# GRU stack: the input rows of batches 2 to 7 are normalised by GpSimd instead of ScalarE

### What is the reference?

```python
def _mingru(x, Wz, bz, Wh, bh):
    z = sigmoid(einsum('bsi,hi->bsh', x, Wz) + bz)
    h_tilde = tanh(einsum('bsi,hi->bsh', x, Wh) + bh)
    a = clip(1.0 - z, 1e-8, 1.0 - 1e-8)
    return linear_scan(a, z * h_tilde)          # h[t] = a[t] h[t-1] + z h_tilde

def _stack(x, ...):                             # 4 layers
    h = x
    for i in range(4):
        h_new = _mingru(h, Wz[i], bz[i], Wh[i], bh[i])
        if i > 0:
            h_new = h_new + h
        h = layernorm(h_new, gamma, beta)
    return h

def reference(x, ctx, cond, ...):               # x, ctx: (8, 512, 512), cond: (8, 512)
    # the stack runs forward and on the flipped sequence; here Wz = Wh = ctx, bz = bh = cond
    h = concatenate([stack(layernorm(x)), flip(stack(flip(layernorm(x))))], -1)
    x = x + einsum('bsi,hi->bsh', h, fusion_W) + fusion_b
    h = gelu(einsum('btd,hd->bth', layernorm(x), absmean(W_fc)))
    return x + einsum('bth,dh->btd', layernorm(h) * ln_w + ln_b, absmean(W_proj))
```

### Which lines change?

The call of `norm_x` leaves ScalarE's slots, where it stood between the gates of chunk 2 and chunk 3, and a `norm_x` of GpSimd is called behind the clip of chunk 2 in the same slots. It computes x * rs + nb with one tensor_scalar for each of four tiles of 128 tokens, with the same waits and the same semaphore. Batches 0 and 1, before the slots, stay on ScalarE.

```diff
@@ ScalarE, slots @@
             sizes(s, 1)
             made(s)
-            norm_x(batch(s + 1))
             norm(tail(s - 3), 0)
             gates(job(s - 2), 3)
@@ GpSimd @@
+        def norm_x(b):
+
+            if b is None:
+                return
+            w = NTOK[("x", b)]
+            e.wait_ge(s_xb, b + 2)
+            e.wait_ge(s_t2, max(T2N[(*NTOK_OF[w - 2], m)] for m in range(KC)) + 1)
+            for i in range(4):
+                e.tensor_scalar(ntok[w % 2][:, i, :], xbuf[:, i, :], rs[:, b % 2, i:i + 1], nb[:, b % 2, i:i + 1], ALU.mult,
+                                ALU.add).then_inc(s_xn, 1)
@@ GpSimd, slots @@
             keep(job(s - 2), 2)
+            norm_x(batch(s + 1))
             inv(tail_b(s - 4), 1)
             inv(tail_b(s - 3), 0)
```

### What does the profiler show before the change?

One profiled execution on the slowest core, in us unless ns is written; L12 is line 12 of the kernel. 1 busy time (PEld: TensorE's weight loads), 2 busy tenths in 40 slices (PEclk: granted clock), 3 DMA queues, 4 the chain that ended last, 5 costly groups with the idle time before them and its releaser, 6 DMA issues.

```text
span 1538.4 us, 22933 instructions
## 1 busy us (share of the span) xinstructions
PE 1518.7 (99%) x7744; PEld 1202.7 (78%) x7744; DVE 1307.8 (85%) x2021; ACT 1021.6 (66%) x1688; POOL 829.6 (54%) x1013
## 2 busy tenths in 40 slices
PE   9999999999999999999999999999999999999999
PEld 7877888888888888888888877777777777777776
DVE  8998999999899989999888887786877777776786
ACT  7988789898687897787987444445454444444354
POOL 6766657578868678676788632331423333332331
PEclk9999999999999999999999999999999999999999
DMA  4211212321312112122044551030302020111000
GB/s 171 76 37 68 103 56 90 124 69 63 123 40 85 56 41 90 65 94 89 29 145 143 193 171 42 1 110 1 96 15 89 22 89 22 62 48 41 29 20 36
DMA packets 73157, 113.20 MB, mean 74 GB/s; under 512 B 5193, under 2 KB 37961, under 8 KB 69970
## 3 DMA queue, kind: packets, MB, share of 16 engines
q1 hardware_dynamic: 72754, 111.21, 21.3%
q10 hardware_dynamic: 288, 0.52, 0.1%
HBM read 73.95 MB, written 37.77 MB: 73 GB/s over the span
## 4 chain that ended last, share of the span: by engine, by line
PE 50%; DVE 2%; ACT 1%; issue 0%; POOL 0%; DVEq 0%; ACTq 0%; POOLq 0%
PE ps L639 15%; PE ps L620 14%; PE ps L572 11%; PE ps L499 6%; PE ps L519 1%; PE ps L585 1%; PE ps L533 1%; PE ps L649 1%; DVE bnp L1132 1%; PE ps L662 0%; ACT H L876 0%; DVE H L1120 0%; DVE yb L1112 0%; ACT AH L880 0%; DVE H L1121 0%
## 5 line engine op out<-in xcount | busy, mean ns | idle before, releaser
L499 PE MATMUL ps<-AH,WH 128*128 128x512 f32 x896 | 366.9, 409 | 7.8 <-DVE H L1121 6.1
L499 PE MATMUL ps<-AL,WH 128*128 128x512 f32 x896 | 351.0, 392 | 0.0
L499 PE MATMUL ps<-AH,WL 128*128 128x512 f32 x896 | 349.4, 390 | 0.0
L1587 POOL TENSOR_TENSOR H<-H,yb 128x512 f32<-128x512 f32 x192 | 245.9, 1291 | 8.5 <-DVE yb L1112 1.3
L1112 DVE TENSOR_TENSOR_SCAN yb<-ab,ps 128x512 f32<-128x512 f32 x192 | 231.9, 1208 | 15.5 <-POOL ab L1578 9.1
L950 ACT ACTIVATE g<-ps 128x512 f32<-128x512 f32 x128 | 76.5, 598 | 248.7 <-PE ps L620 248.7
L837 ACT ACTIVATE yb<-ps,ncnd 128x512 f32<-128x512 f32 x224 | 158.2, 706 | 87.3 <-PE ps L499 84.2
L499 PEld LDWEIGHTS ps<-AH,WH 128*128 128x128 f32 x896 | 168.5, 188 | 46.3 <-DVE H L1121 8.6
L1307 DVE SCALAR_TENSOR_TENSOR gl<-g,wbcol,gh 128x512 fp32r<-128x512 f32 x118 | 116.9, 991 | 97.7 <-ACT gh L960 97.6
L499 PEld LDWEIGHTS ps<-AL,WH 128*128 128x128 f32 x896 | 168.1, 188 | 37.1
L1688 POOL TENSOR_TENSOR rs<-mv,nhalf 128x1 f32<-128x1 f32 x32 | 43.0, 1342 | 282.2 <-DVE mv L1279 282.2
(11 more groups left out here) (193 smaller groups left out, 3230.4 us busy)
## 6 DMA issues: line engine op xcount, KB each, us to landing
hs_scratch<-H SPq DMA_DIRECT2D x16, 1024.0 KB, 5.4
hc<-hs_scratch SPq DMA_DIRECT2D x32, 512.0 KB, 4.4
xr<-in_x SPq DMA_DIRECT2D x32, 256.0 KB, 4.5
out<-ob SPq DMA_DIRECT2D x32, 256.0 KB, 2.2
xbuf<-in_x SPq DMA_DIRECT2D x7, 1024.0 KB, 7.6
RAW<-in_wt SPq DMA_DIRECT2D x16, 256.0 KB, 6.3
stg<-in_fct SPq DMA_DIRECT2D x16, 256.0 KB, 3.2
stg<-in_pjt SPq DMA_DIRECT2D x16, 256.0 KB, 2.9
```

The lines of the kernel that those rows point to most:

```text
L499: r = e.matmul(GATE[i % 3][:], w[:, q, m * 128:(m + 1) * 128], a[:, q, :], start=(n == 0), stop=(n == 11))
L1587: e.tensor_tensor(H[s][:, m, :], H[s][:, m, :], yb[i % 5][:], ALU.add).then_inc(s_v, 1)
```

### What were the times without the change?

| what | value |
| --- | --- |
| median of 3 runs | 1540.48 us |
| profiled execution, its own time | 1540.21 us |
| its span | 1538.4 us |
| PE busy | 1518.7 us (99%) |
| DVE busy | 1307.8 us (85%) |
| ACT busy | 1021.6 us (66%) |
| POOL busy | 829.6 us (54%) |
| granted TensorE clock | 9 tenths or more in all 40 slices |
| `norm_x` on ScalarE, L863 | x30, median 881 ns |

### What was expected?

Up to about 860 us TensorE was taken as the bound (PE at 99%). New waits of 10.8 us, less 1.5 us absorbed, gave a forecast of 1549.8 us, range 1543.5 to 1555.5.

### Faster or slower?

New time over old: 1.0103, so slower.

The changed kernel takes 1556.68 us (median of 4 runs, 1554.93 to 1557.03) against 1540.51 us in the same comparison: a ratio of 1.0103 with a 95% interval of 1.0085 to 1.0120, that is 16.2 us slower. Its runs are spread over 2.1 us, those of the kernel before over 0.4 us. The fastest of the four, 1554.93 us, has a mean granted TensorE clock of 0.999, the other three, 1556.59 us and more, 0.998. The profiled execution took 1556.78 us, with a span of 1555.0 us.

The account below looks back on a forecast made before the run.

Parts of the forecast that it names:

- The direction and the main cause: Whole kernel: GpSimd's added work can make TensorE wait; chance 0.86 of being slower by over 0.2%.
- ScalarE's freed time: Batches 2 to 7: ScalarE loses four normalisations, 2.99 us per slot, giving time back only where TensorE waits for it.
- GpSimd's price: Behind GpSimd's clip of chunk 2: four tensor_scalars at 765 ns each take 3.06 us.
- The slots with a second tail: Ahead of batches 3, 5, 7: inverse deviation 2.3 us later delays tail rows; 2.2 us new TensorE wait each.
- The other slots: Batches 2, 4, 6: input rows late, 1.0 us, plus 0.4 us for the later scan that frees the bank.
- The sum: New TensorE waits over all six slots: 3 x 2.2 + 3 x 1.4 = 10.8 us.
- the discount: 1.5 us taken off the added waits, since a delayed TensorE then waits less where it waits today.

### Why was the prediction wrong in size and right in direction?

**The direction and the main cause.** It was forecast that the kernel becomes slower because GpSimd's new work makes TensorE wait. The kernel went from 1540.51 to 1556.68 us. With the work taken off ScalarE and left out, it took 1540.25 us; with half of the tiles on GpSimd, 1544.36 us; with the ScalarE work in place and four operations of the same size added to GpSimd, 1560.83 us. So the cause is GpSimd's 3.04 us per batch, put ahead of two things that it works off in the order of the program and that TensorE soon needs: the inverse deviation of a second tail (the second direction of layer 0, in three of the six slots) and the clip of chunk 3, without which the scan can't free a bank. Both have some slack, but less than 3 us: with 1.5 us instead of 3.04 TensorE waited 0.8 us at the most for the second tail, instead of 2.0. Of the 16.2 us, 12.9 us are TensorE's waits with what restarting costs, and 3.4 us are a lower TensorE clock behind the longest of them (with transposes of the identity matrix put into that wait, and nothing else changed, the kernel took 1553.28 us; the two parts come from two comparisons and agree with the 16.2 us to 0.1).

**ScalarE's freed time.** The prediction gave it no value, because TensorE hardly waited for ScalarE. That held: with the work merely left out there, and next to nothing given to GpSimd, the kernel took 1540.25 us, ratio 0.9998 (0.9988 to 1.0008).

**GpSimd's price.** Four tiles were to take 3.06 us, from a similar operation of 765 ns. They took 3.04 us.

**The slots with a second tail.** The prediction had 2.2 us of new wait for each of the three. From the first product's start to the second's it is 3.69 us before (462.09 to 465.78) and 6.08 us after (470.39 to 476.47), so 2.4 us, of which 1.97 us are on record as TensorE's wait for the tail's rows. The chain was the one forecast: inverse deviation, tail rows, transposes.

**The other slots.** The prediction had 1.4 us for each of the other three: 1.0 because the input rows come late, and 0.4 for the scan that frees a bank. No working stood behind the 0.4, so that the waits came out near it is luck. The recorded waits are 0.92 to 1.11 and 0.45 to 0.47 us, but the steps measure 1.9, 2.1 and 1.9 us. In the slot of batch 4, product to product is 3.19 us before (388.06 to 391.25) and 4.50 after (394.34 to 398.84), which is 1.3 us for a wait of 1.11. A wait costs more than the idle time on record. Matmuls start 0.23 us apart when nothing is waited for, but each is recorded as 0.39 us long, and the idle time is counted only from that recorded end: 0.16 us of the loss are hidden there. Four transposes behind a wait take 0.66 us instead of 0.60, too. This term was too small by some 0.6 us, three times.

**The sum.** 3 x 2.2 + 3 x 1.4 = 10.8 us should have been 3 x 2.4 + 1.9 + 2.1 + 1.9 = 13.1 us; the kernel with TensorE kept occupied, where the clock does not fall, measured 12.9 us more than the kernel before. Forecast were 9.3 us in all, and 16.2 were measured. Of the 6.9 us between them, 3.4 are the clock, 1.5 the discount below, and the rest these terms.

**The clock, the step that was missing.** No term stood for a fall of TensorE's clock; in the kernel before, the granted clock is 9 tenths or more in every slice. This is the largest part of what was missing. Behind two of the three waits of 1.97 us the matmuls started 0.43 us apart instead of 0.23, which makes the product behind the wait 1.6 us longer each time. The median lost 3.4 us by it. It doesn't fall behind every such wait, and the runs spread over 2.1 us: the one with the higher mean clock, 0.999 instead of 0.998, took 1554.93 us and the others 1556.59 us or more. The Trainium skill says in "TensorE: Matmul & The Clock Gate", What's actually happening, that throttled is the default state and activity releases it. The runs agree: with TensorE at work through the wait, the mean granted clock was 1.0 in all five. The Trainium skill says in the same page, under Wait — 56ns, not 53.3ns?, that cold matmuls of 512 columns start 426.7 ns apart. The 0.43 us here agree.

**The discount.** 1.5 us were taken off, since a later TensorE would wait less elsewhere. It did not: its waits for the double scans of layer 0 are 6.1 us in both traces, and the shift between the traces is flat to 0.2 us from one batch to the next. The other engines are as late as TensorE by then, so later waits don't shrink. No row spoke for this term.

### What carries over to other kernels?

When work moves to an engine with idle time, look at what stands next in that engine's in-order queue and when the bottleneck needs it: half of the work cost 3.8 us here and all of it 12.9 us, as only what exceeds the slack counts, and 3.4 us for the clock came on top. Price each new wait of TensorE from the start of one product to the start of the next, and where it comes near 2 us, reckon with a fall of the clock behind it: 1.6 us each time here, in two cases of three of the profiled execution. Don't take off anything for waits elsewhere unless they wait for something that TensorE's lateness doesn't move too.

### What did the runs show of the hardware?

A wait of 1.97 us, with TensorE at work ahead of it and behind it, was enough for the granted clock to fall, in two of three such waits of one execution, and it came back after some eight matmuls at 0.43 us. In the slowest execution of the kernel with four operations added to GpSimd it fell behind each of six waits of 1.93 to 2.98 us. Behind waits of 1.11 and 0.47 us no such step shows, nor behind one of 1.29 us that was followed by transposes of the identity matrix. Such transposes, 1.75 us of them inside the wait of 1.97 us, kept the clock at 1.0 and narrowed the spread of the runs from 2.1 us to 0.1 us: a spread that appears with a change can itself point to the clock.
